# Cross-attention and quantised feed-forward on one core: attention orders rewritten around GpSimd's two-operand work, and one wide reciprocal in place of two instructions

## The chip, the core and the metric

The kernel runs on one core of a Trainium2 chip. A core has five engines with an instruction queue each: TensorE (PE, matrix products and transposes), VectorE (DVE), ScalarE (ACT), GpSimd (POOL) and SyncE (SP, here only DMA issues). They wait for each other through semaphores alone. The metric is device time in microseconds of one launch; lower is better.

## The reference

Shapes: x is 32 batches of 100 rows of 512; the context y is 32 batches of 361 rows of 256, whose last 16 rows ("dca") have key and value weights of their own. There are 16 heads of 32.

```
x = x + xattn(layernorm(x), y)
x = x + ffn(layernorm(x))

xattn: q = ln_head(x Wq + bq);  k = ln_head(y_main Wk + bk);  v = y_main Wv + bv
       k_dca, v_dca = from y_dca with Wkv_dca
       ctx = softmax(q k^T * 32^-0.5) v + softmax(q k_dca^T * 32^-0.5) v_dca
       return ctx Wo + bo
ffn:   three ternary-weight products (512 -> 1408 twice, 1408 -> 512) of 8-bit quantised rows
```

ln_head is a layer norm over the 32 numbers of a head. The softmax divides by the sum of its exponentials; the kernel does that after the product with v.

## The kernel before

**Stages.** A set-up splits the projection weights into a high and a low part, prepares the dca keys and values of all batches and stores them to DRAM. Then comes the attention, one batch after the other, software-pipelined: while the scores of batch b run, the queries, keys and values of b+1 and the first keys of b+2 are made, and the context of b-1 is finished and projected. Then the feed-forward runs over 25 tiles of 128 rows.

**The order is written by hand.** Each engine has a function `body(b)` that lists its steps for one pass of the pipeline (POOL L488, PE L714, ACT L1030, DVE L1389). The function `steps` (L276) writes the first three passes out, loops two passes at a time over the next 26, and writes the last five out. No scheduler comes between: what stands in `body` is the order on the engine, and a step whose semaphore is not there holds up all behind it. Numbers of batches (`prev2`, `prev`, `b`, `next1`, `next2`) say for which batch a step works.

**PSUM.** Two banks, PJ0 and PJ1 (A and B in the bodies, swapped every pass), take all projections and transposes but the scores (Z, four banks), the turned probabilities (PT, one bank) and the context (CTX). Before PE writes A or B, `freed(...)` (L707) makes it wait until the last reader of that bank is done.

**Steps that matter here.**

- PE: `scores(b, g)` (L646) makes the scores of four heads at once, g = 0 to 3; `turn_p` (L664) transposes probabilities, `context` (L674) multiplies them with V; `turn_d`, `context_d` do the same for dca; `turn_k`, `turn_q`, `turn_x` transpose K, Q and the normalised x; `project_k`, `project_v`, `project_q`, `project_o` are projections, each product in three terms of high and low parts; `turn_r` (L630) transposes RE, the reciprocal sums spread over the 32 columns of each head, so that they can multiply the context, which stands transposed.
- DVE: `row_max(b, g, i)` (L1324) is the maximum of two heads' scores; `copy_dca` (L1315) takes the dca scores out of Z; `high_k`, `high_q`, `high_y`, `high_ctx` cast a tile to its high part; `bias_k`, `var_k`, `norm_k` and `bias_q`, `var_q`, `norm_q` are the head norms; `norm_x`, `low_x` belong to the layer norm of x; `dca_shift` and `dca_scale` (L1335) are the small softmax; `spread_r` (L1350) makes RE; `norm_ctx` (L1364) multiplies it with the context; `add_x` is the residual sum.
- POOL: `low_k`, `low_q`, `low_y`, `low_ctx` subtract the high part from the full tile (L436); `k_norm`, `q_norm`, `x_norm` raise a variance to the power -0.5 (L439); `residual` adds the output bias to x (L459). Each is a TENSOR_TENSOR with two SBUF operands. The subtractions and the residual go over 356 to 722 columns, the powers over 1 or 16.
- ACT: `softmax` is the exponential of one head, `copy_pt`, `copy_v`, `copy_ctx`, `copy_d`, `high_x` move tiles out of PSUM, `affine_k`, `affine_q` scale and shift, `square_k`, `square_q` square; `weight_pieces` works a piece of the feed-forward weights off between them in the first two and the last three batches.

The lines at the centre of the change, before:

```
def spread_r(b):
    need(dve, rt_done, num(b))
    dve.reciprocal(rrec[:, :], rsum[b[1] % 2][:, :]).then_inc(r_rec, 1)
    dve.wait_ge(r_rec, num(b) + 1)
    dve.tensor_copy(heads(RE[:, :]), spread(rrec[:, :], HD)).then_inc(r_spread, 1)
```

rsum holds the 16 sums of a row, and `spread` reads each of them 32 times.

Of the kernel before, what the change touches and what calls it, by code (L numbers as in the profile page):

```python
# [56 lines left out]
def build(nc, x, yT, ydT, wq, wk, wv, wkd, wvd, wo, bq, bk, bv, bkd, bvd, bo,  # L57
# [5 lines left out]
    with ExitStack() as ctx:  # L63
# [13 lines left out]
        def pair(name, shape, stack):  # L77
# [47 lines left out]
        dmax, dsum, drec, drat, rrec = (sb(n, [S1, H], F32, early) for n in ("dmax", "dsum", "drec", "drat", "rrec"))  # L125
# [96 lines left out]
        r_rec, r_spread, rt_done, ctx_normed, ctx_high, ctx_low, o_done, x1_ready = (  # L222
            sem(n) for n in ("r_rec", "r_spread", "rt_done", "ctx_normed", "ctx_high", "ctx_low", "o_done", "x1_ready"))
# [78 lines left out]
        WEIGHED = (0, 1)  # L302
# [118 lines left out]
        def _(pool):  # L421
# [66 lines left out]
            def body(b):  # L488
                prev2, prev, next1, next2, next3 = (shift(b, k) for k in (-2, -1, 1, 2, 3))
                if live(next1):  # L490
                    low_q(next1)
                    low_k(next1, 1)
                if live(prev):
                    low_ctx(prev)
                if live(next2):
                    k_norm(next2, 0)
                if live(next1):
                    low_k(next1, 2)
                if live(next2):
                    k_norm(next2, 1)  # L500
                    k_norm(next2, 2)
                    low_k(next2, 0)
                if live(next1):
                    residual(next1)
                if live(next2):
                    q_norm(next2)
                if live(next3):
                    low_y(next3)
                    x_norm(next3)
# [43 lines left out]
        def _(pe):  # L553
# [160 lines left out]
            def body(b):  # L714
                prev2, prev, next1, next2, next3 = (shift(b, k) for k in (-2, -1, 1, 2, 3))
                A, B = (PJ[b[1] % 2], PJ[1 - b[1] % 2])
                if live(prev):
                    turn_p(prev, 2, 0)
                if live(next1):
                    freed((next1, xt_low, num(next1) + 1))  # L720
                    project_k(next1, 2, A)
                if live(prev):
                    turn_p(prev, 2, 1)
                if live(prev2):
                    freed((next1, k_biased, CH * num(next1) + 2), (b, v_copied, CH * num(b) + 3), (b, v_copied, CH * num(b) + 2), (b, qt_full, num(b) + 1), (prev2, d_copied, num(prev2) + 1))
                    project_o(prev2, B)
# [4 lines left out]
                if live(next1):  # L731
                    freed((next1, k_biased, CH * num(next1) + 3))
                    turn_k(next1, 0, A)
                if live(prev):
                    context(prev, 1)
                    turn_p(prev, 3, 0)
                if live(next1):
                    freed((prev2, x1_ready, num(prev2) + 1), (next1, k_biased, CH * num(next1) + 2))
                    project_q(next1, B)
                if live(prev):  # L740
                    turn_p(prev, 3, 1)
                    context(prev, 2)
                    turn_p(prev, 3, 2)
                if live(next1):
                    freed((next1, kt_full, CH * num(next1) + 1))
                    turn_k(next1, 1, A)
                    freed((next1, q_biased, num(next1) + 1))
                    turn_k(next1, 2, B)
                if live(b):
                    turn_p(b, 0, 0)  # L750
                    scores(b, 1)
                if live(prev):
                    freed((next1, kt_full, CH * num(next1) + 2), (next1, kt_full, CH * num(next1) + 1), (next1, k_biased, CH * num(next1) + 3), (next1, xt_low, num(next1) + 1), (next1, k_biased, CH * num(next1) + 1), (prev2, ctx_normed, num(prev2) + 1))
                    turn_d(prev, A)
                if live(b):
                    turn_p(b, 0, 1)
                if live(prev):
                    context(prev, 3)
                    context_d(prev)
                if live(b):  # L760
                    turn_p(b, 0, 2)
                if live(next1):
                    freed((next1, kt_full, CH * num(next1) + 3))
                    project_v(next1, 0, B)
                if live(b):
                    scores(b, 2)
                if live(next1):
                    freed((prev, d_copied, num(prev) + 1), (next1, kt_full, CH * num(next1) + 2))
                    turn_q(next1, A)
                if live(b):  # L770
                    turn_p(b, 1, 0)
                if live(prev):
                    freed((next1, v_copied, CH * num(next1) + 1), (next1, kt_full, CH * num(next1) + 3), (next1, q_biased, num(next1) + 1), (prev2, x1_ready, num(prev2) + 1))
                    turn_r(prev, B)
                if live(b):
                    context(b, 0)
                if live(next1):
                    freed((next1, qt_full, num(next1) + 1))
                    project_v(next1, 1, A)
                if live(b):  # L780
                    turn_p(b, 1, 1)
                if live(next2):
                    freed((prev, ctx_normed, num(prev) + 1), (next1, v_copied, CH * num(next1) + 1), (next1, kt_full, CH * num(next1) + 3), (next1, q_biased, num(next1) + 1), (prev2, x1_ready, num(prev2) + 1), (next1, k_biased, CH * num(next1) + 2), (b, v_copied, CH * num(b) + 3), (b, v_copied, CH * num(b) + 2), (b, qt_full, num(b) + 1), (prev2, d_copied, num(prev2) + 1), (b, kt_full, CH * num(b) + 2), (b, kt_full, CH * num(b) + 1), (b, k_biased, CH * num(b) + 3), (b, xt_low, num(b) + 1), (b, k_biased, CH * num(b) + 1))
                    project_k(next2, 0, B)
                if live(next1):
                    freed((next1, v_copied, CH * num(next1) + 2))
                    project_v(next1, 2, A)
                if live(b):
                    scores(b, 3)
                    turn_p(b, 1, 2)  # L790
                if live(next2):
                    freed((next2, k_biased, CH * num(next2) + 1))
                    turn_x(next2, B)
                    freed((next1, v_copied, CH * num(next1) + 3), (next1, v_copied, CH * num(next1) + 2), (next1, qt_full, num(next1) + 1), (prev, d_copied, num(prev) + 1), (next1, kt_full, CH * num(next1) + 2), (next1, kt_full, CH * num(next1) + 1), (next1, k_biased, CH * num(next1) + 3), (next1, xt_low, num(next1) + 1), (next1, k_biased, CH * num(next1) + 1), (prev2, ctx_normed, num(prev2) + 1), (b, v_copied, CH * num(b) + 1), (b, kt_full, CH * num(b) + 3), (b, q_biased, num(b) + 1), (shift(b, -3), x1_ready, num(shift(b, -3)) + 1), (b, k_biased, CH * num(b) + 2))
                    project_k(next2, 1, A)
# [98 lines left out]
        def _(act):  # L894
# [135 lines left out]
            def body(b):  # L1030
                prev2, prev, next1, next2, next3 = (shift(b, k) for k in (-2, -1, 1, 2, 3))
                A, B = (PJ[b[1] % 2], PJ[1 - b[1] % 2])
                if live(prev):
                    softmax_dca(prev)
                    copy_pt(prev, 2, 1)
                if live(next1):
                    square_k(next1, 2)
                if live(prev):
                    copy_pt(prev, 2, 2)
                if live(next1):  # L1040
                    affine_k(next1, 0, A)
                if live(b):
                    softmax(b, 0)
# [606 lines left out]
```

## Time and profile before

| what | us |
|---|---|
| median of three runs (1409.39 to 1415.02) | 1414.72 |
| the profiled execution, whole | 1407.2 |
| its span from first to last instruction | 1405.3 |
| 27 middle batches, 168.1 to 997.3 | 829.2 |
| one batch, TensorE at its high level throughout | 30.2 |

| engine | busy us | share of the span |
|---|---|---|
| PE | 1223.2 | 87% |
| DVE | 1125.8 | 80% |
| ACT | 959.6 | 68% |
| POOL | 755.2 | 54% |

Busy shares are means over stages with different limits. A batch of the attention is read from the waits of its engines and from the timeline of one batch. The start of the span is set-up; the end is the feed-forward.

### The profile page before, as it was taken

Reading aid. Unit: us, or ns where it says so; the run is one execution under the profiler, and the core shown is the slowest. Engines: PE = TensorE matmul, PEld = TensorE weight load, DVE = VectorE, ACT = ScalarE, POOL = GpSimd, SP = SyncE. Lnnn points to the kernel's source line nnn. Section 1 sums busy time; section 2 is a strip of 40 time slices with the busy share of each in tenths; the row PEclk is TensorE's granted clock in tenths of the full one; section 3 lists DMA queues with packets and bytes.
Section 4 is the critical chain, followed back from the end, with each engine's and each line's share of the span. In section 5 each row is a group of like instructions: output and inputs, shape, how many; then the busy total and the mean of one; then the engine's idle time right before and its main releaser. Section 6 shows DMA issues by size and latency. Waiting matters only on the chain.

```text
span 1405.3 us, 31799 instructions
## 1 busy us (share of the span) xinstructions
PE 1223.2 (87%) x10460; PEld 849.9 (60%) x10460; DVE 1125.8 (80%) x2155; ACT 959.6 (68%) x2254; POOL 755.2 (54%) x531
## 2 busy tenths in 40 slices
PE   4368899999999999999999999999987659999997
PEld 2146676777776777777677777767654424444453
DVE  5756799898888879888887988888764369999995
ACT  1237877777777677777767777776786547777775
POOL 3475666676777667677766767776651012221210
PEclk9787999999999999999999999999997779999998
DMA  6214411111111111111111111111132111111110
GB/s 216 74 62 136 147 33 33 32 26 25 31 26 30 38 26 25 25 31 27 29 38 26 25 25 31 27 29 38 37 90 70 48 36 61 46 59 46 54 50 31
DMA packets 77580, 68.00 MB, mean 48 GB/s; under 512 B 49120, under 2 KB 57312, under 8 KB 77536
## 3 DMA queue, kind: packets, MB, share of 16 engines
q1 hardware_dynamic: 73024, 49.08, 12.9%
q10 hardware_dynamic: 4512, 18.36, 4.1%
q8 instruction: 24, 0.39, 0.1%
q14 instruction: 20, 0.16, 0.0%
HBM read 51.16 MB, written 16.25 MB: 48 GB/s over the span
## 4 chain that ended last, share of the span: by engine, by line
PE 50%; DVE 28%; ACT 10%; issue 8%; POOL 1%; DMA 1%; ACTq 1%; DVEq 0%; POOLq 0%; SPq 0%
PE PJ L561 28%; PE PT L670 7%; PE CTX L683 3%; PE Z L660 3%; DVE Kb L1298 3%; DVE nmax L1327 2%; ACT Zsq L1135 2%; PE Z L835 2%; DVE Qb L1279 2%; DVE ZQ L1555 1%; DVE Qb L1269 1%; ACT Pb L994 1%; PE PT L848 1%; DVE qvar L1273 1%; PE PJ L621 1%
## 5 line engine op out<-in xcount | busy, mean ns | idle before, releaser
L439 POOL TENSOR_TENSOR kr<-kvar,half 128x16 f32<-128x16 f32 (+1 forms) x96 | 296.2, 3091 | 119.7 <-DVE kvar L1293 119.7
L994 ACT ACTIVATE Pb<-Z,nmax 100x345 f32<-100x345 f32 x512 | 276.2, 549 | 21.1 <-DVE SD L1322 14.8
L1006 ACT ACTIVATE PTs<-PT 128x400 f32<-128x400 f32 (+1 forms) x384 | 192.4, 501 | 85.5 <-PE PT L670 76.1
L670 PE MATMUL PT<-ident,Pb 100*128 100x100 f32 (+1 forms) x1536 | 211.7, 262 | 33.6 <-ACT PTs L1006 33.5
L1327 DVE TENSOR_REDUCE nmax<-Z 100x2 f32<-100x690 f32 x256 | 222.3, 869 | 16.6 <-PE Z L660 16.6
L670 PEld LDWEIGHTS PT<-ident,Pb 100*128 100x128 f32 (+1 forms) x1536 | 165.9, 151 | 83.2 <-ACT PTs L1006 35.4
L439 POOL TENSOR_TENSOR fs<-fs,half 128x1 f32<-128x1 f32 x75 | 41.3, 551 | 202.3 <-DVE fs L1507 115.8
L835 PE MATMUL Z<-W,XQT 128*128 128x512 fp8e4 (+1 forms) x600 | 130.3, 368 | 1.6 <-issue 0.8
L1286 DVE TENSOR_TENSOR Kb<-PJ,Bk 128x512 f32<-128x512 f32 (+1 forms) x96 | 65.9, 687 | 72.3 <-PE PJ L561 72.3
L439 POOL TENSOR_TENSOR qr<-qvar,half 100x16 f32<-100x16 f32 x32 | 94.0, 2936 | 50.6 <-DVE qvar L1275 50.6
L994 ACT ACTIVATION_READ_ACCUMULATOR Pb<-Z,nmax 100x1 f32 x512 | 104.8, 205 | 0.0
L962 ACT ACTIVATE Ksq<-Kb 128x512 f32<-128x512 f32 (+1 forms) x96 | 60.6, 631 | 60.1 <-DVE Kb L1286 57.5
L683 PE MATMUL CTX<-PTs,V 128*32 128x100 f32 (+1 forms) x3072 | 97.5, 262 | 0.4 <-ACT PTs L1006 0.4
L835 PEld LDWEIGHTS Z<-W,XQT 128*128 128x128 bf16 x600 | 59.3, 99 | 62.0 <-issue 7.8
L439 POOL TENSOR_TENSOR xr<-xvar,half 100x1 f32<-100x1 f32 x32 | 19.3, 604 | 142.5 <-DVE xvar L1249 142.5
L985 ACT ACTIVATE V<-PJ 128x512 f32<-128x512 f32 (+1 forms) x96 | 57.2, 596 | 45.6 <-PE PJ L561 45.4
L1298 DVE TENSOR_TENSOR Kb<-Kb,kr 128x512 f32<-128x512 f32 (+1 forms) x96 | 84.3, 879 | 0.6 <-POOL kr L439 0.5
L859 PE MATMUL PJ<-W,HQT 128*128 128x512 fp8e4 x275 | 72.7, 385 | 8.1 <-ACT HQT L1162 8.1
L683 PEld LDWEIGHTS CTX<-PTs,V 128*32 128x32 f32 (+1 forms) x3072 | 67.7, 113 | 17.9 <-issue 6.0
L1291 DVE TENSOR_REDUCE kvar<-Ksq 128x16 f32<-128x512 f32 (+1 forms) x96 | 64.8, 675 | 13.0 <-ACT Ksq L962 12.9
L976 ACT ACTIVATE KF<-PJ,norm 128x512 f32<-128x512 f32 (+1 forms) x96 | 70.5, 734 | 2.8 <-PE PJ L621 2.4
L1354 DVE COPY RE<-rrec 100x512 f32<-100x512 f32 x32 | 66.6, 2081 | 1.1
(214 smaller groups left out, 3198.5 us busy)
## 6 DMA issues: line engine op xcount, KB each, us to landing
Yf<-yT SPq DMA_DIRECT2D x32, 361.0 KB, 3.3
Xb<-x SPq DMA_DIRECT2D x32, 200.0 KB
x_scratch<-X SPq DMA_DIRECT2D x32, 200.0 KB
XC<-x_scratch SPq DMA_DIRECT2D x25, 256.0 KB, 2.7
out<-OUT SPq DMA_DIRECT2D x25, 256.0 KB, 2.0
RW<-w1r ACTq DMA_DIRECT2D x8, 704.0 KB, 4.4
RW<-w2r ACTq DMA_DIRECT2D x8, 704.0 KB, 4.1
RW<-w3r ACTq DMA_DIRECT2D x8, 704.0 KB, 4.1
```

The source lines that it names most:

```text
L439: pool.tensor_tensor(dst, src, half[0:rows, 0:n], ALU.pow).then_inc(ready, 1)
L561: mm = pe.matmul(out_, l, r, start=n == 0, stop=n == len(terms) - 1)
L670: mm = pe.transpose(PT[0:ROWS[c], j * S1:j * S1 + S1], Pb[0:S1, g % 2, j, c * P:c * P + ROWS[c]], ident[0:S1, 0:S1])
L683: mm = pe.matmul(CTX[HD * j:HD * j + HD, g * S1:g * S1 + S1], V[b[1] % 2][0:K, c, HD * h:HD * h + HD], PTs[CH * (g % 2) + c][0:K, j * S1:j ...
L835: mm = pe.matmul(bank_[:, 0:NCOL[n]], XQT[t[1] % 2][:, c * P:c * P + P], W12[w][:, c * HID + NOFF[n]:c * HID + NOFF[n] + NCOL[n]], start=c ...
L859: mm = pe.matmul(YB[:, :], HQT[:, k * P:k * P + P], W3[:, k * QD:k * QD + QD], start=k == 0, stop=k == HC - 1)
L976: act.activation(KF[(b[1] + c) % 2][:, :, 0:R], src, ACT.Identity, bias=KB_, scale=KW).then_inc(kt_full, 1)
L994: act.activation(Pb[0:S1, g % 2, j, :], S[j][0:S1, 0:MAIN], ACT.Exp, bias=nmax[:, h:h + 1], accum_out=rsum[b[1] % 2][:, h:h + 1]).then_inc ...
L1006: act.activation(PTs[CH * (g % 2) + c][0:ROWS[c], :], PT[0:ROWS[c], 0:GROUP * S1], ACT.Copy).then_inc(pt_copied, 1)
L1298: dve.tensor_tensor(heads(Kb[c][0:R, :]), heads(Kb[c][0:R, :]), spread(kr[0:R, c, :], HD), ALU.mult).then_inc(k_normed, 1)
L1327: dve.tensor_reduce(nmax[:, h:h + 2], Z[0:S1, 2 * i:2 * i + 2, 0:MAIN], X, ALU.max, negate=True).then_inc(s_max, 1)
L1354: dve.tensor_copy(heads(RE[:, :]), spread(rrec[:, :], HD)).then_inc(r_spread, 1)
```

## The change

The `body` of all four computing engines is written in another order, and the lists of `freed` follow from it. `spread_r` takes the reciprocal of the sums while it spreads them, in one instruction over 512 numbers, and the tile rrec and the semaphore r_rec are gone. `steps` writes five passes out in front of the loop instead of three and loops over 24. ACT's body is cut at another place of its cycle, so that its passes are numbered two higher. The sums of the feed-forward weights' magnitudes are taken up in batch 3 instead of 1 (`WEIGHED`).

```diff
-            for k in range(3):
+            for k in range(5):
                 body((0, k))
-            with eng.Fori(0, (BATCH - 6) // 2) as i:
-                body((i, 3))
-                body((i, 4))
+            with eng.Fori(0, (BATCH - 8) // 2) as i:
+                body((i, 5))
+                body((i, 6))
...
-        WEIGHED = (0, 1)
+        WEIGHED = (0, 3)
...
-                dve.reciprocal(rrec[:, :], rsum[b[1] % 2][:, :]).then_inc(r_rec, 1)
-                dve.wait_ge(r_rec, num(b) + 1)
-                dve.tensor_copy(heads(RE[:, :]), spread(rrec[:, :], HD)).then_inc(r_spread, 1)
+                dve.reciprocal(heads(RE[:, :]), spread(rsum[b[1] % 2][:, :], HD)).then_inc(r_spread, 1)
```

**DVE, in the loop, from the second pair of row maxima (nmax) to the normalisation of Q (Qb).** Before:

```order
L1327 TENSOR_REDUCE nmax<-Z 100x2
...
L1255 CAST Y1high<-Yf 128x722
L1352 RECIPROCAL rrec<-rsum 100x16
L1354 COPY RE<-rrec 100x512
L1279 TENSOR_TENSOR Qb<-Qb,qr 100x512
L1308 CAST KT0high<-KF 128x4x89
```

After:

```order
L1324 COPY SD<-Z 100x64
L1329 TENSOR_REDUCE nmax<-Z 100x2 x2
L1354 RECIPROCAL RE<-rsum 100x512
L1281 TENSOR_TENSOR Qb<-Qb,qr 100x512
L1370 TENSOR_TENSOR CF<-PJ,CT 128x400
...
L1245 BN_STATS xstat<-Xb 100x6
```

The two instructions for RE are one; the cast of Y has moved ahead to the start of the pass, the last cast of K behind; the product with the context (CF) has moved up right behind the normalisation of Q.

**PE, written-out passes, around the turning of Q (L601, Qb) and of RE (L633); L660 are scores, L670 turnings of probabilities, L683 and L701 context, L561 with Wv the projection of V.** Before:

```order
L561 MATMUL PJ<-Wvlow,Y1high 128x512
L660 MATMUL Z<-KT0high,QT0high 100x362 x4
...
L601 MATMUL PJ<-ident,Qb 128x100 x4
L670 MATMUL PT<-ident,Pb 128x100 x4
L633 MATMUL PJ<-ident,RE 128x100 x4
```

After:

```order
L683 MATMUL CTX<-PTs,V 32x100 x12
L670 MATMUL PT<-ident,Pb 128x100 x4
L701 MATMUL CTX<-PdT,VB 128x100 x4
L633 MATMUL PJ<-ident,RE 128x100 x4
...
L561 MATMUL PJ<-Wvhigh,Y1high 128x512
...
L601 MATMUL PJ<-ident,Qb 128x100 x4
L660 MATMUL Z<-KT0high,QT0high 100x362 x4
```

RE was turned behind Q and behind the scores of group 2; it is now turned ahead of both, and ahead of the first chunk of V.

**POOL, one pass in the loop; L439 are powers, L436 subtractions, L459 the residual.** Before:

```order
L436 TENSOR_TENSOR CNlow<-CF,CNhigh 128x400
...
L439 TENSOR_TENSOR kr<-kvar,half 128x16
...
L436 TENSOR_TENSOR KT0low<-KF,KT0high 128x4x89
...
L439 TENSOR_TENSOR kr<-kvar,half 128x16
...
L439 TENSOR_TENSOR kr<-kvar,half 89x16
L436 TENSOR_TENSOR KT1low<-KF,KT1high 128x4x128
...
L459 TENSOR_TENSOR XBo<-Xb,Bo 100x512
...
L439 TENSOR_TENSOR qr<-qvar,half 100x16
```

After:

```order
L436 TENSOR_TENSOR KT0low<-KF,KT0high 128x4x89
...
L436 TENSOR_TENSOR CNlow<-CF,CNhigh 128x400
...
L439 TENSOR_TENSOR kr<-kvar,half 128x16
...
L439 TENSOR_TENSOR kr<-kvar,half 128x16
...
L439 TENSOR_TENSOR kr<-kvar,half 89x16
...
L459 TENSOR_TENSOR XBo<-Xb,Bo 100x512
L436 TENSOR_TENSOR KT1low<-KF,KT1high 128x4x128
...
L439 TENSOR_TENSOR qr<-qvar,half 100x16
```

The three powers of K now stand in a row, and the residual stands between the last of them and the first subtraction of the next K.

## Rows read from the trace of the kernel before

**Rows 1.** Stretches: from:to, length, busy us (instructions) by engine, clock, DMA
```profile
168.10:997.30 829.20, 782.11 (x7727) 585.62 (x7728) 713.78 (x1328) 604.87 (x1594) 575.67 (x325) 0.98 0.13 30
566.20:597.70 31.50, 29.79 (x288) 22.34 (x287) 25.63 (x50) 22.22 (x59) 21.52 (x13) 0.95 0.12 28
597.70:627.90 30.20, 28.46 (x288) 21.29 (x288) 26.71 (x50) 22.46 (x59) 20.95 (x13) 1.00 0.12 29
```

**Rows 2.** List of waits, whole span: who waited for whom, total, times, longest
```profile
PE PJ L601 <- DVE Qb L1279: 46.3, 30, 3.6
```

**Rows 3.** Timeline of PE in one batch: start, length, line, tiles, shape, count
```profile
596.80 0.42 PE L660 MATMUL Z<-KT0high,QT0high 32*100 32x362 f32 x4
...
597.89 0.60 PE L621 MATMUL PJ<-ident,Kb 128*128 128x128 f32 x4
598.42 0.72 PE L683 MATMUL CTX<-PTs,V 128*32 128x100 f32 x24
...
608.33 0.51 PE L670 MATMUL PT<-ident,Pb 100*89 100x100 f32 x4
608.62 0.48 PE L561 MATMUL PJ<-Wvhigh,Y1high 128*128 128x512 f32 x1
...
610.20 0.42 PE L660 MATMUL Z<-KT0high,QT0high 32*100 32x362 f32 x4
...
612.48 0.54 PE L601 MATMUL PJ<-ident,Qb 100*128 100x100 f32 x4 [1.54 <-DVE Qb L1279]
```

**Rows 4.** Timeline of DVE, then of POOL, in the same batch
```profile
608.71 0.53 DVE L1255 CAST Y0high<-Yf 128x722 fp32r<-128x722 f32 x1
...
609.43 2.31 DVE L1354 COPY RE<-rrec 100x512 f32<-100x512 f32 x1
611.65 0.68 DVE L1279 TENSOR_TENSOR Qb<-Qb,qr 100x512 f32<-100x512 f32 x1
...
606.81 2.91 POOL L439 TENSOR_TENSOR qr<-qvar,half 100x16 f32<-100x16 f32 x1 [1.38 <-DVE qvar L1275]
609.68 1.77 POOL L436 TENSOR_TENSOR Y0low<-Yf,Y0high 128x722 fp32r<-128x722 f32 x1
```

**Rows 5.** Instructions on tile RE: duration ns min/median/max, first and last start
```profile
L1354 DVE COPY RE<-rrec x32: 426/2272/2341, 147.5 to 1111.9; 100x512 f32<-100x512 f32 x32
```

**Rows 6.** DVE groups, 168 to 997 us: count | busy us, mean ns | idle before
```profile
L1342 DVE RECIPROCAL drec<-dsum 100x16 f32<-100x16 f32 x27 | 6.8, 253 | 0.9
...
L1275 DVE TENSOR_SCALAR qvar<-qvar 100x16 f32<-100x16 f32 x27 | 4.7, 175 | 0.9
...
L1362 DVE RECIPROCAL wscale<-wdeq 128x3 f32<-128x3 f32 x1 | 0.2, 176 | 0.0
```

**Rows 7.** More groups of the same view: the chain's durations
```profile
L1327 DVE TENSOR_REDUCE nmax<-Z 100x2 f32<-100x690 f32 x216 | 187.6, 869 | 0.0
...
L1322 DVE COPY SD<-Z 100x64 f32<-100x64 f32 x109 | 23.4, 214 | 0.1
...
L1273 DVE TENSOR_REDUCE qvar<-Qsq 100x16 f32<-100x512 f32 x27 | 18.3, 678 | 0.0
...
L1348 DVE TENSOR_TENSOR Pd<-DE,drat 100x256 f32<-100x256 f32 x27 | 11.5, 425 | 0.9
...
L1308 DVE CAST KT0high<-KF 128x512 fp32r<-128x512 f32 x26 | 11.0, 423 | 0.2
L1340 DVE TENSOR_REDUCE dsum<-DE 100x16 f32<-100x256 f32 x27 | 10.9, 405 | 0.0
```

**Rows 8.** Streams on POOL by line: duration ns min/median/max, first and last start
```profile
L459 POOL TENSOR_TENSOR XBo<-Xb,Bo x32: 1268/1719/1727, 103.6 to 1072.2; 100x512 f32<-100x512 f32 x32
...
L436 POOL TENSOR_TENSOR KT0low<-KF,KT0high x48: 880/1183/1203, 74.6 to 1028.2; 128x512 fp32r<-128x512 f32 x32, 128x356 fp32r<-128x356 f32 x16
```

**Rows 9.** Timeline of SP and of ACT at the start of the attention
```profile
48.45 0.38 SPq L345 DMA_DIRECT2D KT0high<-kd_scratch  x1
...
63.61 0.63 ACT L962 ACTIVATE Ksq<-Kb 128x512 f32<-128x512 f32 x1 [23.53 <-DVE Kb L1286]
```

More of the change, by code:

```diff
@@ L124, in build @@
         rsum = [sb(f"rsum{i}", [S1, H], F32, early) for i in range(2)]
-        dmax, dsum, drec, drat, rrec = (sb(n, [S1, H], F32, early) for n in ("dmax", "dsum", "drec", "drat", "rrec"))
+        dmax, dsum, drec, drat = (sb(n, [S1, H], F32, early) for n in ("dmax", "dsum", "drec", "drat"))
         KT, V = [None, None], [None, None]
@@ L1032, in body @@
                 A, B = (PJ[b[1] % 2], PJ[1 - b[1] % 2])
-                if live(prev):
[L1034 to L1037, printed above, removed]
+                if live(prev2):
+                    softmax(prev2, 7)
+                weight_pieces(prev2, 1)
+                if live(prev2):
+                    copy_pt(prev2, 0, 1)
+                if live(prev):
+                    copy_v(prev, 0, B)
+                    affine_q(prev, A)
@@ L1038, in body @@
+                if live(prev2):
+                    copy_pt(prev2, 0, 2)
+                    softmax(prev2, 8)
+                    softmax(prev2, 9)
+                    copy_pt(prev2, 1, 0)
+                    softmax(prev2, 10)
+                    softmax(prev2, 11)
+                weight_pieces(prev2, 2)
+                if live(b):
+                    square_k(b, 0)
                 if live(prev):
-                    copy_pt(prev, 2, 2)
-                if live(next1):
-                    affine_k(next1, 0, A)
+                    copy_v(prev, 1, B)
@@ L1042, in body @@
+                if live(prev2):
+                    copy_pt(prev2, 1, 1)
                 if live(b):
-                    softmax(b, 0)
+                    square_k(b, 1)
                 if live(prev):
-                    copy_pt(prev, 3, 0)
+                    copy_v(prev, 2, A)
+                if live(prev2):
+                    softmax(prev2, 12)
                 if live(b):
-                    softmax(b, 1)
-                    softmax(b, 2)
-                    softmax(b, 3)
-                weight_pieces(b, 0)
+                    high_x(b, B)
@@ new lines, in body @@
+                if live(prev2):
+                    copy_pt(prev2, 1, 2)
+                    softmax(prev2, 13)
+                    softmax(prev2, 14)
+                if live(b):
+                    square_k(b, 2)
+                if live(prev2):
+                    copy_pt(prev2, 2, 0)
+                    softmax(prev2, 15)
+                weight_pieces(prev2, 3)
+                if live(prev2):
+                    softmax_dca(prev2)
+                    copy_pt(prev2, 2, 1)
+                if live(b):
+                    affine_k(b, 0, A)
@@ L1059, in body @@
-                if live(b):
-                    copy_pt(b, 0, 0)
-                if live(next1):
-                    affine_k(next1, 2, B)
+                    softmax(prev, 2)
+                    softmax(prev, 3)
+                weight_pieces(prev, 0)
+                if live(prev2):
+                    copy_pt(prev2, 3, 1)
+                    copy_d(prev2, A)
+                if live(b):
+                    square_q(b)
+                if live(prev2):
+                    copy_pt(prev2, 3, 2)
@@ L1108, in body @@
-                weight_pieces(b, 3)
+                    affine_k(b, 2, A)
+                if live(prev):
+                    softmax(prev, 4)
+                    softmax(prev, 5)
+                if live(prev2):
+                    copy_ctx(prev2)
+                if live(prev):
+                    softmax(prev, 6)
             act.wait_ge(o_ready, 1)
@@ L1421, in body @@
                     row_max(b, 1, 1)
-                if live(next2):
-                    high_y(next2)
                 if live(prev):
```

225 lines of the change are left out of this document (93 added, 132 removed).

## Prediction

> **What bounds the kernel now.** Read first where the time lies. The stretch from 168 to 997 us holds 27 of the 32 batches in 829.2 us, 30.7 us a batch [rows 1]; feed-forward and ramps keep their work. So the question is what one batch of the attention costs. A batch with TensorE at 2.4 GHz throughout takes 30.2 us; one in which a stretch runs at 1.2 GHz takes 31.5 [rows 1]. (829.2 - 27 x 30.2) / 1.3 says that some ten of the 27 are of that kind, which makes the 0.5 us between 30.2 and the mean. Over the 27, PE is busy for 782 us and VectorE for 714 [rows 1], so PE sets the pace only while VectorE is never late. The list of waits says where it is late: PE's turning of Q waited 46.3 us in 30 waits for DVE's Qb [rows 2]. The timeline shows one. PE starts the scores of group 2 at 610.20, needs 0.7 us for them, and stands still until 612.48 [rows 3]. DVE spent that time in the copy that spreads the softmax reciprocals (RE): 2.31 us from 609.43, and Qb's normalisation follows only at 611.65 [rows 4]. The same copy has taken 0.43 us elsewhere [rows 5]; here it ends when GpSimd's Y0low subtraction, which began at 609.68 and took 1.77, has ended [rows 4]. So a two-operand stream on POOL stops a fast DVE copy for its whole length. GpSimd's power is another matter: the cast Y0high ran from 608.71 in its usual 0.53 us in the middle of a 2.91 us power [rows 4]. I count streams (L436, L459) as blockers and powers (L439) not. PE is busy 28.46 of a batch's 30.20 [rows 1], but pipelined ends hide part of a wait. From start to start this one costs 1.6 (2.28 less the 0.68 that scores need), and I give 0.5 to shorter ones (the last K chunk, Pd, XN), of which 0.2 is open idle time. That leaves **28.1 us of PE's own work**, which the new order could reach.
>
> **The new reciprocal.** Removed: a reciprocal of 16 numbers and the 2.3 us copy, 2.56 us of DVE a batch. Added: one reciprocal over 512 numbers. No row has one that long, so it is bounded. On 3 numbers it takes 176 ns, on 16 it takes 253; a TENSOR_SCALAR on 16 takes 175 [rows 6]. The slope is 77 ns over 13 numbers, 5.9 ns each, and 512 of them make 3.0 us, with the start **3.1 us**. The lower bound is one number a pass, 0.68 us, as the reduction of 512 takes [rows 7]. The upper one is eight passes a number: a reduction over 256 takes 0.405 and over 512 takes 0.678 [rows 7], 1.07 ns a number, so 8.5 ns and 4.5 us in all. I take 3.1: it stands on the same operation, and both other ends contradict its slope. It has one SBUF input, and the 16-number form shows no stretching, so I let no stream stop it.
> The Trainium skill, "VectorE: DVE Perf Modes" (section "First, the fixed hardware budget"), says that the reciprocal is an iterative divide with a repeat count of 8. The rows' slope is below that. By that count the step below would be 1.4 us longer; it is the last rival.
>
> **The moved orders: DVE's chain against PE's.** Both now meet at the turning of RE, which PE does ahead of V's first chunk and of Q's turning. Count from PE's first matmul of scores, group 0 (0.0); they take 0.74, DVE sees them at 0.8. Neighbours on DVE overlap by 0.08.
> Two row maxima of 0.87 and a copy of 0.21 [rows 7]: to 2.6. The cast of the first K chunk (0.42) would end at 2.9, but POOL's residual now stands ahead of its low part: the third K power starts when that chunk's variance is done (about -0.8), runs 2.9, and the residual, 1.27 alone [rows 8], streams from 2.1 to 3.4. The cast ends at 3.7. The small softmax's scaling (0.41, 0.25, 0.17, 0.43) would take 1.4; its ratio has two SBUF inputs and meets the stream of K's low part (1.18 [rows 8], 3.8 to 4.9), so Pd is ready at 5.4. PE wants it at 5.1 with the hand-over: 0.3 lost. Two K normalisations and the bias of Q, 0.68 each (Q's projection is done by then): 7.2. Q's squares on ACT and its variance: 8.2. A copy and two maxima: 9.9, overlapped. Reciprocal 3.1: **13.0**; PE starts 0.15 later, as at 612.48 after 611.65 plus 0.68 [rows 3, 4]: 13.1.
> PE's own way there: before, scores 0 at 596.80 to Q's turning at 612.48 is 15.7 [rows 3]. Off go the waits in it (1.6 and 0.4) and four groups that now stand behind the meeting point: K's first turning 0.53 (now ahead of scores), a turning of P 0.29, V's first chunk 1.58 and scores 0.68 [rows 3]. That is 3.1, and leaves **10.6**. So PE waits 13.1 - 10.6 = 2.5 us, where it waited 2.1 a batch before.
> Behind the meeting point nothing is late for long. V's first chunk (1.5) covers Q's normalisation and the product with the context, both queued behind the reciprocal on DVE (0.68 and 0.57). Later casts and XN still meet POOL's streams (Q's low, K's low, the context's low stand in a row), by some 2 us, but DVE has idle time there until the next scores; I find the results 0 to 0.2 us ahead of PE at XN, at the low part of XN^T and at V's last bank. Being out by a little there costs up to 0.5.
> **Step: 28.1 + 2.5 = 30.6 us** against 30.2, both at the high clock. The idle stretch in front of RE's turning is about as long as the one it replaces, so I carry over the 0.5 of low clock. 27 x 0.45 = 12 us.
>
> **Edits at nothing.** Five steps written out and 12 loop turns in place of 3 and 13: same instructions. Semaphore r_rec and tile rrec: gone with their 0.1 us, counted. ACT's list is the old one cut at another place with small swaps; it is busy 22.5 of 30.2 [rows 1], and the rest covers those. ACT now waits for the stored tables ahead of its first attention work instead of behind batch 0's preparation. That work starts at 63.61, when DVE's Kb comes, and the first load out of the stored tables, which needs them all, goes out at 48.45 [rows 9]. So the wait is long passed; without that cover it would cost what the stores take past 63. The two first weight loads go out earlier on its queue, with nothing behind them that waits. The weights' sums are used in batch 3 instead of 1, and first needed in batch 29. The first two and last three batches carry ACT's weight pieces; I leave them as they are, within 4 us either way.
>
> **Sum.** The profiled execution took 1407.2 us (span 1405.3), the median of three runs 1414.7, 0.5% more. 1407.2 + 12 = 1419 for a profiled one; on the median, 1414.7 + 12 = **1427 us**. The main case by itself: a step of 30.2 to 31.2 gives 1415 to 1442.
>
> **Rivals** (times on the median).
> 1. *Collisions cost less* (20%). If cast and ratio slip in ahead of the streams, Pd is ready 1.1 earlier, but Q's bias then waits for PE until 5.1; the chain ends 0.8 earlier and the step is 29.8: 1405. Against it: the RE copy began 0.25 before the stream and still lost [rows 4]. For it: no row shows this cast beside a stream.
> 2. *A cheap reciprocal* (11%). At 0.68 us DVE is done at 10.6 and RE's turning waits no more. The step is 28.1 + 0.3, and with no idle stretch most of the low clock goes too: 28.4 to 28.9, 27 x 2.0 = 54 us less, 1361. This is the other side, and it decides as soon as the reciprocal takes under 2.6 us (step under 30.2). Against it stand the three rows of the slope.
> 3. *Eight passes a number* (7%): 4.5 us, step 32.0, 27 x 1.7 = 46 more: 1460.
>
> **How the numbers follow.** The forecast holds 62%. A difference of about 0.5% (7 us) is what a measurement of this kernel can tell from none. Of the 62, 41 lie above it, 17 within and 4 below; of the first rival's 20, 12 are faster and 8 within; the second is faster, the third slower. Faster 4 + 12 + 11 = 27, same 17 + 8 = 25, slower 41 + 7 = 48. The range leaves out the second and third rival (18%) and runs from the first rival's lower end, with ramps, to a step of 31.4: 1393 to 1450.
>
> **What would show it.** Right: RECIPROCAL RE near 3.1 us with little scatter; PE's main wait moved from Qb at the turning of Q to RE at its turning, about 2 us a batch; a smaller wait of PE for Pd; DVE near 28 us busy a batch; steps of 30.6. Wrong in the term that matters most: a reciprocal under 2.6 us, or no PE wait for RE. Wrong in the collisions: the K cast at 0.42 and the ratio at 0.17 throughout. Wrong behind the meeting point: PE waits for XN or for its low part of over 0.3 us a batch.

## The result: 3.7% slower, and the profile after

| kernel | median us | lowest to highest | 27 middle batches, us | mean of one |
|---|---|---|---|---|
| before | 1414.8 | 1409.4 to 1415.0 | 829.2 | 30.7 |
| after | 1465.2 | 1464.3 to 1470.0 | 890.9 | 33.0 |

The ratio is 1.037 (95% interval 1.035 to 1.039). The two profiled executions have spans of 1405.3 and 1467.8 us, 62.5 apart. The profile of before is of a shorter execution than the median (1407.2 us at a mean clock of 0.946, where executions of 1415 us show 0.937) and that of after is of the longest of its four (1470.0), so the pair lies 12 us further apart than the medians, and all sums and counts of batches below hold for the profiled executions. Of the 62.5, 61.7 us lie in the 27 middle batches, 3.5 in what comes ahead of them, and what follows is 2.7 shorter. So the question is again what one batch costs.

The new instruction, from the page's costliest groups (line, engine, operation, count, busy us, mean ns, idle before):

```profile
L1354 DVE RECIPROCAL RE<-rsum 100x512 f32<-100x512 f32 x32 | 107.0, 3343 | 0.0
```

The list of waits of after (who waits for whom, total us, times, longest us), where [rows 2] had Qb:

```profile
PE PJ L633 <- DVE RE L1354: 69.9, 30, 3.1
PE PJ L691 <- DVE Pd L1350: 8.7, 27, 0.4
```

TensorE's wait for Qb at its turning is gone, but for two (4.8 us in all) outside the middle batches. In its place PE waits 2.33 us a batch (69.9 / 30) at the turning of RE, where before it waited 1.54 (46.3 / 30). The place and the size are close to what was forecast. Now the same meeting in the timelines of one batch, PE first (start, length, line, tiles, shape, count, and the idle time with what ended it):

```profile
566.81 0.41 PE L660 MATMUL Z<-KT0high,QT0high 32*100 32x362 f32 x4
...
569.51 0.39 PE L561 MATMUL PJ<-Wqlow,XNThigh 128*100 128x512 f32 x1
569.74 0.40 PE L561 MATMUL PJ<-Wqhigh,XNThigh 128*100 128x512 f32 x1
...
572.67 0.36 PE L691 MATMUL PJ<-ident,Pd 100*128 100x100 f32 x2 [0.34 <-DVE Pd L1350]
...
577.09 1.06 PE L701 MATMUL CTX<-PdT,VB 128*128 128x100 f32 x8
580.45 0.90 PE L633 MATMUL PJ<-ident,RE 100*128 100x100 f32 x4 [2.30 <-DVE RE L1354]
581.05 0.78 PE L561 MATMUL PJ<-Wvhigh,Y1high 128*128 128x512 f32 x1
581.62 0.63 PE L561 MATMUL PJ<-Wvhigh,Y1low 128*128 128x512 f32 x1
582.05 0.63 PE L561 MATMUL PJ<-Wvlow,Y1high 128*128 128x512 f32 x1
```

DVE in the same batch:

```profile
569.31 0.42 DVE L1310 CAST KT1high<-KF 128x512 fp32r<-128x512 f32 x1
...
570.47 1.59 DVE L1347 TENSOR_TENSOR drat<-drec,rsum 100x16 f32<-100x16 f32 x1
572.10 0.43 DVE L1350 TENSOR_TENSOR Pd<-DE,drat 100x256 f32<-100x256 f32 x1
...
576.96 3.34 DVE L1354 RECIPROCAL RE<-rsum 100x512 f32<-100x512 f32 x1
580.22 0.63 DVE L1281 TENSOR_TENSOR Qb<-Qb,qr 100x512 f32<-100x512 f32 x1
```

GpSimd in the same batch:

```profile
568.83 2.04 POOL L459 TENSOR_TENSOR XBo<-Xb,Bo 100x512 f32<-100x512 f32 x1
570.84 1.19 POOL L436 TENSOR_TENSOR KT1low<-KF,KT1high 128x512 fp32r<-128x512 f32 x1
575.40 2.90 POOL L439 TENSOR_TENSOR qr<-qvar,half 100x16 f32<-100x16 f32 x1 [3.37 <-DVE qvar L1277]
578.27 1.72 POOL L436 TENSOR_TENSOR Y0low<-Yf,Y0high 128x722 fp32r<-128x722 f32 x1
```

Read them together. RE is ready at 580.30, TensorE was done with the context products at 578.15, so it stands for 2.3 us. What comes behind the stand is the part that no step of the prediction has: V's products follow each other at 0.43 us (581.62 to 582.05), where Q's, of the same 512 columns, followed at 0.23 ahead of the stand (569.51 to 569.74). The stretches of time show why (from:to, length, busy us and instructions of PE, PEld, DVE, ACT and POOL, then the granted clock, 1.00 being 2.4 GHz; DMA share; GB/s). First the 27 batches, a shorter and a longer batch, then the surroundings of the stand:

```profile
171.60:1062.50 890.90, 820.42 (x7725) 619.77 (x7726) 773.48 (x1300) 604.34 (x1595) 579.71 (x325) 0.93 0.12 28
633.90:666.60 32.70, 30.07 (x291) 22.59 (x288) 28.66 (x48) 22.62 (x60) 21.64 (x13) 0.95 0.11 27
666.60:700.50 33.90, 31.30 (x288) 23.68 (x289) 28.65 (x49) 22.40 (x60) 21.49 (x13) 0.90 0.11 26
576.00:579.80 3.80, 2.15 (x38) 1.79 (x36) 3.80 (x3) 3.55 (x12) 3.80 (x2) 1.00 0.00 0
579.80:586.70 6.90, 6.25 (x31) 4.90 (x32) 3.08 (x6) 1.62 (x3) 0.18 (x1) 0.51 0.32 66
586.70:590.00 3.30, 3.30 (x19) 2.67 (x19) 3.23 (x9) 3.02 (x11) 1.68 (x2) 1.00 0.03 4
```

The batch of the timelines is one of the longer kind. From 0.6 us ahead of the end of its stand, TensorE is granted 1.2 GHz for 6.8 us, and then 2.4 GHz again. By the clock records a low stretch comes in every one of the 27 batches: in 18 of half that length (batches of 32.5 to 32.7 us), begun 0.3 to 0.5 us ahead of the stand's end or some 1.2 behind it, and in nine of the long kind (33.8 to 34.0). Before, nine in 27 had the short one. The mean clock of the 27 fell from 0.98 [rows 1] to 0.93.

### The profile page after: what moved, and what is told of

Its sections match the earlier page's. It is cut to its first block, busy times and chain, and to the rows that moved or that the text cites. A ratio compares the mean times of both kernels' runs of the same rounds, so it can differ in the third digit from the quotient of the medians.

```text
span 1467.8 us, 31594 instructions
## 1 busy us (share of the span) xinstructions
PE 1266.6 (86%) x10460; PEld 887.9 (60%) x10460; DVE 1196.5 (82%) x2123; ACT 958.7 (65%) x2254; POOL 760.8 (52%) x531
## 4 chain that ended last, share of the span: by engine, by line
PE 47%; DVE 33%; ACT 10%; issue 6%; POOL 2%; DMA 1%; ACTq 0%; DVEq 0%; SPq 0%; POOLq 0%
PE PJ L561 26%; DVE RE L1354 7%; PE PT L670 6%; DVE nmax L1329 5%; PE Z L660 5%; DVE drat L1347 3%; PE CTX L683 2%; ACT Zsq L1137 2%; PE PJ L633 2%; DVE qvar L1275 1%; DVE Kb L1300 1%; DVE ZQ L1551 1%; ACT Qsq L958 1%; PE Z L837 1%; PE PJ L601 1%
## 5 line engine op out<-in xcount | busy, mean ns | idle before, releaser
L439 POOL TENSOR_TENSOR kr<-kvar,half 128x16 f32<-128x16 f32 (+1 forms) x96 | 285.9, 2992 | 25.7 <-DVE kvar L1295 22.7
L670 PE MATMUL PT<-ident,Pb 100*128 100x100 f32 (+1 forms) x1536 | 218.0, 266 | 27.4 <-ACT PTs L1008 26.8
L670 PEld LDWEIGHTS PT<-ident,Pb 100*128 100x128 f32 (+1 forms) x1536 | 170.1, 153 | 103.8 <-issue 39.5
L439 POOL TENSOR_TENSOR qr<-qvar,half 100x16 f32<-100x16 f32 x32 | 95.8, 2995 | 111.5 <-DVE qvar L1277 111.5
L439 POOL TENSOR_TENSOR fs<-fs,half 128x1 f32<-128x1 f32 x75 | 41.1, 549 | 200.0 <-DVE fs L1503 115.0
L1354 DVE RECIPROCAL RE<-rsum 100x512 f32<-100x512 f32 x32 | 107.0, 3343 | 0.0
L1324 DVE COPY SD<-Z 100x64 f32<-100x64 f32 x128 | 28.0, 219 | 94.7 <-PE Z L660 94.7
L683 PE MATMUL CTX<-PTs,V 128*32 128x100 f32 (+1 forms) x3072 | 95.5, 259 | 0.0
L633 PE MATMUL PJ<-ident,RE 100*128 100x100 f32 x128 | 24.8, 337 | 69.9 <-DVE RE L1354 69.9
L436 POOL TENSOR_TENSOR QT1low<-QF,QT1high 128x400 fp32r<-128x400 f32 x16 | 17.1, 1071 | 122.5 <-DVE QT1high L1315 122.5
L436 POOL TENSOR_TENSOR QT0low<-QF,QT0high 128x400 fp32r<-128x400 f32 x16 | 16.8, 1051 | 117.9 <-DVE QT0high L1315 117.9
L683 PEld LDWEIGHTS CTX<-PTs,V 128*32 128x32 f32 (+1 forms) x3072 | 66.4, 112 | 16.1 <-issue 5.8
```

The lines of the kernel that those rows point to most:

```text
L439: pool.tensor_tensor(dst, src, half[0:rows, 0:n], ALU.pow).then_inc(ready, 1)
L670: mm = pe.transpose(PT[0:ROWS[c], j * S1:j * S1 + S1], Pb[0:S1, g % 2, j, c * P:c * P + ROWS[c]], ident[0:S1, 0:S1])
L683: mm = pe.matmul(CTX[HD * j:HD * j + HD, g * S1:g * S1 + S1], V[b[1] % 2][0:K, c, HD * h:HD * h + HD], PTs[CH * (g % 2) + c][0:K, j * S1:j ...
L1354: dve.reciprocal(heads(RE[:, :]), spread(rsum[b[1] % 2][:, :], HD)).then_inc(r_spread, 1)
```

## The experiments

**Theory.** The wide reciprocal makes TensorE stand long enough, in every batch, for its clock to fall; the slow products behind it cost more than the stand itself. **Rivals.** The reciprocal costs just its place in VectorE's chain; or the new order is at fault; or the low clock has a cause other than the stand. All times below are medians, and the ratios of e1 to e12 are to runs of before on the same chip (1410 to 1411 us); that of after is the one above.

| kernel | us | ratio, 95% interval | mean batch, us | stand, us | low clock begins in |
|---|---|---|---|---|---|
| before | 1411 | | 30.7 | 1.54 | 9 of 27 |
| after | 1465 | 1.037 (1.035 to 1.039) | 33.0 | 2.33 | 27 |
| e1 new order, old RE | 1387.1 | 0.982 (0.980 to 0.985) | 30.15 | 1.21 | 0 |
| e2 old order, wide RE | 1450.7 | 1.028 (1.026 to 1.030) | 32.0 | 2.28 | 18 |
| e3 after + 8 products | 1414.0 | 1.002 (1.001 to 1.004) | 31.1 | 0.37 | 0 |
| e4 before + 6 products | 1398.3 | 0.990 (0.988 to 0.992) | 30.25 | none | 0 |
| e5 e1, Y later | 1347.7 | 0.956 (0.954 to 0.958) | 28.8 | none | 0 |
| e6 e5, ratio first | 1333.2 | 0.945 (0.943 to 0.947) | 28.3 | none | 0 |
| e7 after, ratio first | 1406.5 | 0.997 (0.995 to 0.999) | 30.8 | 2.10 | 6 |
| e8 after + 4 products | 1413.8 | 1.002 (1.000 to 1.003) | 31.1 | 1.28 | 0 |
| e9 e6, wide RE | 1409.3 | 0.998 (0.997 to 1.000) | 30.9 | 2.10 | 7 |
| e10 after, half RE | 1384.9 | 0.981 (0.978 to 0.984) | 30.1 | 0.73 | 0 |
| e11 after + 1 product | 1439.5 | 1.020 (1.016 to 1.023) | 31.7 | 1.99 | 11 |
| e12 after + 2 products | 1421.4 | 1.007 (1.005 to 1.010) | 31.45 | 1.75 | 6 |

The stand is PE's main wait by the list of waits, its total over its times in the whole span (29 or 30): at the turning of Q in before, e1 and e2, at the turning of RE in the others; "none" means at most one such wait in the 27 middle batches. In the middle batches it hardly varies: 2.25 to 2.30 in after, 1.49 to 1.54 in before but for the first (1.37). The batches are the 27 between the third and the thirtieth; their starts are those of the first row maximum on DVE, as in [rows 1].

### Order and reciprocal apart: e1 and e2

e1 is the changed kernel with the two old instructions:

```diff
-                dve.reciprocal(heads(RE[:, :]), spread(rsum[b[1] % 2][:, :], HD)).then_inc(r_spread, 1)
+                dve.reciprocal(rrec[:, :], rsum[b[1] % 2][:, :]).then_inc(r_rec, 1)
+                dve.wait_ge(r_rec, num(b) + 1)
+                dve.tensor_copy(heads(RE[:, :]), spread(rrec[:, :], HD)).then_inc(r_spread, 1)
```

> The new order of all engines with the old two instructions for RE (16 reciprocals, then the spreading copy). Theory 'reciprocal': in the new order the copy falls in GpSimd's power and not in its Y stream, so RE costs 0.25 + 0.43 us and PE's wait at the turning of RE (2.4 us a batch) goes. Behind it the normalisation of Q then comes together with the Y stream, which starts right at the end of the power of Q: PE waits some 1.3 us at the turning of Q instead. Batches near 30.0 us at the high clock, fewer with a low stretch: 1385 to 1400 us. Rival 'order': the new order is slow by itself, whatever RE costs: PE waits elsewhere, batches stay above 31.5 us, 1430 us or more.

e2 is the kernel before with the reverse of that edit.

> The old order of all engines with the one wide reciprocal for RE alone. The reciprocal takes 3.34 us in place of 0.25 + 2.3, so the normalisation of Q comes 0.75 later and PE's wait at the turning of Q grows from 1.6 to 2.35 us. Theory 'idle stretch': a PE wait of over 2 us in one piece costs a stretch at 1.2 GHz in nearly every batch, 1.4 us each: batches of 32.4 us, about 1460 us. Rival 'longer chain alone': the low stretches stay as rare as before: batches of 31.4 us, 1430 us.

Measured: 1387.1, as expected, and 1450.7. So the new order without the wide reciprocal is 1.8% faster than before, and the reciprocal alone, in the old order, costs 40 us. In e2 a batch without a low stretch takes 30.9 us, 0.7 more than the 30.2 of before. Its 27 batches last 863.3 us, 34 more than those of before: some 19 of them are that step (27 x 0.7), and some 15 are low clock, which begins in 18 of 27 batches, against nine. The chain-alone rival had said 1430, the theory 1460 with a stretch in nearly every batch; the time lies between them, as the share does.

Why e1 doesn't reach TensorE's own 28.1 us: tile RE (duration ns min/median/max), the wait that is now first, and then DVE and GpSimd in one batch:

```profile
L1356 DVE COPY RE<-rrec x32: 426/427/867, 143.8 to 1087.4; 100x512 f32<-100x512 f32 x32
```

```profile
PE PJ L601 <- DVE CF L1372: 36.3, 30, 1.7
```

```profile
570.71 2.22 DVE L1281 TENSOR_TENSOR Qb<-Qb,qr 100x512 f32<-100x512 f32 x1 [0.62 <-POOL qr L439]
```

```profile
570.64 1.74 POOL L436 TENSOR_TENSOR Y1low<-Yf,Y1high 128x722 fp32r<-128x722 f32 x1
```

The copy of RE takes 0.43 again, where [rows 5] had 2.27. But the Y stream starts the moment the power of Q ends, 0.07 us ahead of the normalisation that needs that power, and now this one is blocked. The wait is put down to CF, which came last on DVE; what held both up is Qb's 2.22 us.

### Filling the stand: e3, e4, e8, e11, e12

If the clock is what costs, giving TensorE useless work in the stand must make the kernel faster. e3 puts eight products, whose result the next turning overwrites, ahead of the wait for RE; e8, e12 and e11 put four, two and one there, and e4 puts six ahead of the old kernel's wait for Qb:

```diff
             def turn_r(b, bk_):
+                for _ in range(8):
+                    pe.matmul(bk_[:, :], Wv[0][:, 0, 0:P], Wv[0][:, 0, :], start=True, stop=True)
                 pe.wait_ge(r_spread, num(b) + 1)
```

> The new kernel with eight idle products of 512 columns (1.9 us at the high clock) put on PE ahead of its wait for RE; they write the bank that the turning of RE overwrites. Nothing else is changed, and PE has more work. Theory 'idle stretch': the low stretches follow from PE standing still there; filled, they go, and batches fall from 33.0 to 31.1 us: 1413 us, at most 1425. Rival: the low stretches have another cause (the kind of products ahead of the wait, or the load of the whole batch): 1465 us as before, or more.

> The kernel before with six idle products (1.4 us) put on PE ahead of its wait for the normalised Q, where it stands still for 1.5 us. Theory 'idle stretch': the low stretches in ten of 27 batches go, 0.5 us a batch, 13 us: 1401 us. Rival (another cause): 1415 us, no difference.

> The changed kernel with 4 products of 512 columns whose result is overwritten ahead of TensorE's wait for the spread reciprocals, where e3_new_filled has 8 (1414.0). They fill about 0.9 of the 2.3 us and leave a stand of about 1.4. Idle theory: the step at full clock is as in e3, 31.1, since VectorE sets it; if a stand of 1.4 us keeps 2.4 GHz, 1414, range 1410 to 1420. Rival, a stand of 1.4 us still costs a low stretch in about every second batch: 1435 to 1445. Rival, any stand here costs what the full one does: 1460 to 1467.

> The changed kernel (1465.2, a stand of 2.33 us per batch, a low-clock stretch in every batch) with one product of 512 columns ahead of TensorE's wait for RE, where e8 has 4 and e3 has 8. It fills 0.23 us and leaves a stand of 2.1, as in e7_new_ratio_first and e9_best_order_wide, which had one low stretch in about five batches. Length theory: the length of the stand decides, so one in five here too: batches 31.1 and 0.3 on average, 1422, range 1417 to 1430. Rival: it isn't the length alone (before had 10 in 27 at 1.54 us): low stretches stay in nearly every batch, 1450 to 1465, or come in some share between.

> The same with two products, 0.47 us filled, a stand of 1.86. Length theory: no more stretches than e11, 1414 to 1422. Rival as in e11: still a stretch in a third of the batches or more, 1428 or above.

The waits for RE in e3, e8, e12 and e11, in this order, from each one's list:

```profile
PE PJ L635 <- DVE RE L1356: 11.1, 30, 1.1
```

```profile
PE PJ L635 <- DVE RE L1356: 38.5, 30, 2.0
```

```profile
PE PJ L635 <- DVE RE L1356: 52.4, 30, 2.5
```

```profile
PE PJ L635 <- DVE RE L1356: 57.6, 29, 2.7
```

And the 27 batches of e3, of e8 and of e4 (the clock is the number behind POOL's):

```profile
168.10:1008.70 840.60, 823.01 (x7941) 619.47 (x7942) 772.95 (x1300) 602.52 (x1595) 582.37 (x325) 1.00 0.13 29
```

```profile
169.50:1010.10 840.60, 798.56 (x7834) 599.51 (x7835) 772.79 (x1301) 601.72 (x1595) 581.57 (x325) 1.00 0.13 29
```

```profile
172.30:989.10 816.80, 811.35 (x7890) 604.61 (x7890) 725.35 (x1329) 606.19 (x1594) 575.38 (x325) 1.00 0.13 30
```

e3 took 1414.0: 51 us less than after, by adding eight products a batch and nothing else. The 27 batches last 840.6 us at a clock of 1.00, and DVE's busy time is that of after (773.0 against 773.5), so nothing in the chain changed. This settles two things. What a batch of the changed kernel costs at full clock is 31.1 us. The other 50.3 us (890.9 less 840.6) are the low clock, and it hangs on TensorE's stand. e8 shows that half the filling does the same: a stand of 1.28 us costs no low stretch at all. With two products 6 of 27 batches have one, with a single product 11, with none all 27. For e12 the expectation held at 1421. For e11 it didn't: the theory that the length decides, carried over from e7 and e9, said 1422, and 1439.5 came, the "share between" that its rival left room for. e4 took 13 us off the old kernel in the same way (1411 to 1398); its 27 batches fell from 829.2 [rows 1] to 816.8, so the nine low stretches there were worth some 12 us.

### What the reciprocal costs by its size: e10

The wide reciprocal over 8 of the 16 heads, which leaves half the heads' RE undone:

```diff
-                dve.reciprocal(heads(RE[:, :]), spread(rsum[b[1] % 2][:, :], HD)).then_inc(r_spread, 1)
+                dve.reciprocal(heads(RE[:, :])[:, 0:H // 2, :], spread(rsum[b[1] % 2][:, 0:H // 2], HD)).then_inc(r_spread, 1)
```

> The changed kernel with the wide reciprocal over 8 of the 16 heads, 256 numbers of 512; the other half of RE is left as it is, so the work of half the heads is left out. Mis-size theory: the reciprocal costs by the number (16 numbers 0.25 us, 512 numbers 3.34 us, so 6.2 ns each), 256 take 1.7 to 1.8 us; TensorE's wait falls from 2.3 to about 0.7, batches to 29.5 without a low stretch, 1465 - 27 x (1.6 + 1.9) = 1370, range 1363 to 1380. Rival, most of the 3.34 us is fixed or is the spread read: 2.5 us or more, wait 1.5, batches 30.3, 1392. Rival to the idle theory, the low clock has another cause than the stand and stays: 1465 - 27 x 1.6 = 1422.

DVE in one batch of e10:

```profile
566.58 1.74 DVE L1354 RECIPROCAL RE<-rsum 100x256 f32<-100x256 f32 x1
568.24 1.93 DVE L1281 TENSOR_TENSOR Qb<-Qb,qr 100x512 f32<-100x512 f32 x1
```

1.74 us for 256 numbers and 3.34 for 512: 6.25 ns a number, which leaves some 0.14 us fixed (an estimate, 3.34 less 512 x 6.25 ns). The wait (0.73) and the clock (no low stretch) came as expected, the time didn't: 1385 where 1370 stood, and batches of 30.1 where 29.5 did. The Y stream, hidden under the long reciprocal in after, now meets the normalisation of Q (1.93 us), as in e1, and TensorE has a new wait behind it:

```profile
PE PJ L601 <- DVE CF L1370: 10.1, 29, 1.0
```

These 0.35 us are over half of the 0.6 by which a batch came out longer; what makes up the rest stays open.

### The order mended: e5, e6, e7, e9

e5 is e1 with a wait more on GpSimd: the Y stream of a batch starts when Qb of the batch ahead is normalised. e6 is e5 with the small softmax's scaling ahead of the K cast on DVE; e7 is the changed kernel with this move alone; e9 is e6 with the wide reciprocal.

```diff
             def low_y(b):
                 pool.wait_ge(y_high, num(b) + 1)
+                need(pool, q_normed, num(b))
...
+                if live(prev):
+                    dca_scale(prev)
                 if live(next1):
                     high_k(next1, 0)
-                if live(prev):
-                    dca_scale(prev)
```

> The kernel e1_new_order_old_re (1387.1 us, batches of 30.15 us) with one wait more: GpSimd starts the second part of a batch's Y only when the Q normalisation of the batch ahead is done. Theory: in e1 TensorE stands 1.2 us per batch at the turning of Q (36.3 us over 30), and only because that normalisation takes 2.2 us beside the Y stream instead of 0.7; with the stream behind it the wait goes, batches come to about 29.0 and the time to 1351 to 1358 us. Rival: the stream, now 0.6 us later, blocks the multiplication of the context or makes the next Y and its products late, so another wait takes over: batches 29.7 or more, 1375 us or more.

> e5 with the row sums, reciprocals and ratio of the distractor softmax put ahead of the K cast on VectorE, so that the ratio no longer starts between two GpSimd streams (it takes 1.6 us there, 0.17 alone). Theory: Pd comes about 1 us earlier, TensorE's stand of 0.5 us for it goes, 27 to 30 batches by 0.4 to 0.5: 11 to 15 us less than e5, 1338 to 1345. Rival: the residual itself blocks the ratio for as long, or the K stream then blocks the K normalisation and with it Q: within 4 us of e5 or above it.

> The changed kernel (1465.2 us) with the same move alone: ratio and Pd ahead of the K cast on VectorE, wide reciprocal kept. VectorE's chain to the wide reciprocal is shortened by the 1 to 1.4 us that the ratio loses between two streams, so TensorE's wait for it falls from 2.3 to about 1.1 us, and its high-clock batch from 31.1 to about 30.0. Idle theory: a stand of 1.1 us is short enough that TensorE stays at 2.4 GHz: 1465 - 27 x (1.1 + 1.9) = 1384, range 1378 to 1395. Rival, the clock falls at this stand whatever its length: 1465 - 27 x 1.1 = 1435, range 1428 to 1445. Rival, the ratio isn't on the chain: 1460 to 1467.

> e6_ratio_before_k_cast (1333.2 us, batches of 28.2) with one difference: the wide reciprocal in place of the reciprocal of 16 sums and its spreading copy. Prices the wide reciprocal alone in the best order. In e6 the small reciprocal begins 12.8 us before TensorE's next such place and RE is ready 0.6 us before TensorE turns it; a reciprocal of 3.34 us from the same start is ready 2.0 us after TensorE's own arrival. Idle theory, with e7_new_ratio_first's one low stretch in five batches at a stand of 2.0: batches 30.2 and 0.3 on average for the stretches, 1333 + 27 x 2.3 = 1395, range 1387 to 1406. Rival, a reciprocal costs its own length: 1333 + 30 x 0.5 = 1348 or less if TensorE has slack elsewhere. Rival, the stretch in every batch as in the changed kernel: 1440.

e5 took 1347.7 and e6 1333.2, **5.5% less than before and the fastest kernel of this study**; both gains were as large as expected or larger. The 27 batches of e6:

```profile
167.50:930.80 763.30, 761.87 (x7725) 580.43 (x7726) 669.79 (x1328) 596.97 (x1594) 571.51 (x325) 1.00 0.14 32
```

PE is busy for 761.9 of 763.3 us, at full clock. DVE, POOL and ACT all have room: the pace is TensorE's alone. The ratio now stands between the two streams instead of waiting for them (DVE, then GpSimd):

```profile
566.79 0.18 DVE L1348 TENSOR_TENSOR drat<-drec,rsum 100x16 f32<-100x16 f32 x1
```

```profile
565.42 1.29 POOL L459 TENSOR_TENSOR XBo<-Xb,Bo 100x512 f32<-100x512 f32 x1
567.84 1.57 POOL L436 TENSOR_TENSOR KT1low<-KF,KT1high 128x512 fp32r<-128x512 f32 x1 [1.13 <-DVE KT1high L1311]
```

e7 missed: 1406.5 where 1384 was expected. DVE in one batch of it:

```profile
571.85 0.18 DVE L1347 TENSOR_TENSOR drat<-drec,rsum 100x16 f32<-100x16 f32 x1
...
573.76 0.69 DVE L1271 TENSOR_TENSOR Qb<-PJ,Bq 100x512 f32<-100x512 f32 x1 [0.34 <-PE PJ L561]
```

The ratio is back at 0.18 us, but of the 1.4 only 0.8 arrives at RE, since Q's bias then waits for TensorE's product; and TensorE, which no longer stands for Pd, comes earlier too. The stand fell to 2.10 only, a batch at full clock to 30.4, and six of 27 batches kept a low stretch. e9 came out like it (1409 where 1395 was expected, up to 1406 by its range): 76 us above e6, from which only the reciprocal differs.

## Why the prediction was wrong, step by step

The direction was right (48% on slower, the likeliest of the three), the size was not: 1427 forecast, 1465 measured, above the range of 1393 to 1450.

**The step that failed** is the sentence "I carry over the 0.5 of low clock", with its reason that the idle stretch in front of RE's turning "is about as long as the one it replaces". The forecast's own figures speak against that reason: it set 2.5 us in one piece against "2.1 us a batch before", but of these 2.1 only 1.6 were one piece, and 0.5 were shorter waits elsewhere in the batch. The stand grew from 1.54 to 2.33 us, and the low clock from nine batches in 27 to all of them, one in three of these with a stretch twice as long. In 27 batches it cost 12.4 us before (829.2 less the 816.8 of e4) and costs 50.3 now; that is 37.9 of the 61.7 us, and the forecast had none of it. e3 shows it by itself: the stand filled, the 50 us are gone. Its price could have been bounded from [rows 1]: a low stretch in every batch instead of ten in 27 is 17 x 1.3 = 22 us more, which by the forecast's own sum is 1449. That should have been a rival with a chance, though it too would have been low, for want of the double stretches.

The other terms:

- *What bounds the kernel*, 28.1 us of PE's own work: right. e6 runs at 28.2 with PE busy throughout. The "some ten" low batches are nine by the clock records; the tenth long one is the first of the 27 (31.6 us), which has no low stretch but waits of 0.84 us for K and 0.48 for XN.
- *The reciprocal*, 3.1 us: right in kind, 0.24 short. The slope of 5.9 ns from 3 and 16 numbers is 6.25 between 256 and 512. No stream stopped it (Y0low ran from 578.27 inside it). The Trainium skill, "VectorE: DVE Perf Modes" (section "First, the fixed hardware budget"), gives the reciprocal a repeat count of 8. The run doesn't bear out the last rival's reading of it, eight passes a number: 6.25 ns are 5.8 times the 1.07 ns of a reduction [rows 7].
- *The collisions*: the place was right and the roles were not. The K cast, forecast to wait for the residual until 3.7, ran in its 0.42 us; it was the residual that was stretched, to 2.04 us where it takes 1.27 alone [rows 8] and 1.29 in e6, away from the cast. The ratio then waited, from ahead of the residual's end to the end of the next stream: 1.59 us where it takes 0.17. Counted from scores 0 (566.81), Pd was ready at 5.7 (forecast 5.4) and RE at 13.5 (13.0). Since TensorE stood 0.34 for Pd (0.3 forecast) and was itself 0.7 later at the meeting point (11.3 for 10.6), the wait came out at 2.33 (2.5).
- *Step at full clock*: 30.6 forecast, 31.1 by e3 and e8. Reciprocal (0.24) and ratio (0.3) make up the 0.5. Times 27, some 13 us.
- *Behind the meeting point*, 0 to 0.5: right. The list of waits has two for Qb there (4.8 us in the whole run) and one each for XN (2.1) and its low part (0.6).
- *Edits at nothing and ramps*: right, +3.5 and -2.7 us.
- *Rivals.* The third gave 1460, close to the measured time for a wrong reason: the reciprocal is far from 4.5 us. The second, a cheap RE, is what e1 does with other means; it came to 1387, not 1361, for it overlooked that Q's normalisation would then meet the Y stream; with the stream moved behind it, e5 came to 1348. What the first one describes, a ratio that slips in ahead of the streams and a bias of Q that then waits for PE, is e7: RE is ready 12.7 us after scores 0, 0.8 earlier than in after, as it said. That its 1405 is also near the 1406.5 of e7 is luck: a batch at full clock takes 30.4 us there, not 29.8, and low stretches come in six batches, not ten.

Added up over the 27 batches, with e4 and e3 as the two kernels at full clock: 23.8 us from the step (840.6 less 816.8; 12 forecast) and 37.9 from the clock (50.3 less 12.4; none forecast), which makes the measured 61.7.

What stays open is what makes a stand cost a low stretch in one batch and not in the next. In one and the same kernel the share falls with the stand's length: 27, 11, 6 and 0 batches at 2.33, 1.99, 1.75 and 1.28 us (after, e11, e12, e8). But length alone doesn't rank kernels with other orders: before had nine at 1.54 us, e7 six at 2.10, e2 18 at 2.28. And within one kernel it tells nothing: in before, stands of 1.49 to 1.54 us come with a low stretch and without; in after, from the fourth batch on, one long stretch and two short ones follow in turn, at stands of 2.27 to 2.30.

## What to carry to other kernels

When a change lengthens the one wait at which TensorE stands, don't price it by its microseconds alone: look up the granted clock behind the wait, and bound it by a low-clock stretch in every batch; here even that bound was passed. A wait that can't be removed can be tested, and here half repaired, with products whose result nobody reads. And before an instruction is widened to save a small one, multiply out its slope: an operation with a price per number doesn't become cheap by being one operation.

## What the runs showed of the hardware

- Idle time at TensorE's stand cost more than work there. Four useless products a batch (some 0.9 us of work) took 51 us off a kernel of 1465.
- A low stretch showed 1.4 us in a batch (31.1 to 32.5) and a double one some 2.8 (33.8 to 34.0), more than the 0.8 us that the stand itself had grown by.
- Which of two engines is stopped where GpSimd and VectorE meet wasn't told by who began first. The Trainium skill, "SBUF — State Buffer" (section "Who interferes with whom"), says that a DVE instruction with two SBUF inputs contends with a GpSimd instruction that reads SBUF, and that issue order decides who blocks. e1's normalisation of Q, with two inputs, agrees: by the profile, whose spans on GpSimd are rough, it began 0.07 us behind the Y stream and took 2.22 us instead of 0.69. Two places in after don't. The K cast began 0.48 us behind the residual and ran in its usual 0.42, and the ratio, already waiting at 570.47, let a stream go first that began at 570.84. Both held in all 27 batches (means of 0.42 and 1.60 us).
- Two GpSimd streams back to back left VectorE no gap: an operation of 0.17 us that came 0.4 us ahead of the seam waited through the whole second one (1.59 us). In e6 it fell into the 1.1 us between the two and took 0.18.
